# Row-sum inverses by 32x32 transposes, and one query projection with its rope in each pass of an attention and mixture-of-experts kernel

### What does this kernel compute?

```python
q, k = _rope(heads(x @ Wq)), _rope(heads(x @ Wk))       # four query heads share a key and value head
scores = (einsum('bhsd,bhtd->bhst', q, k) + alibi) / sqrt(64)
scores = where(causal, 30 * tanh(scores / 30), -inf)
probs  = softmax(scores)
ctx    = einsum('bhst,bhtd->bhsd', probs, v)
y      = ctx @ Wo + bo
x = x + layernorm(y);  x = x + layernorm(moe(layernorm(x)))
```

### Which lines change?

- `inverse_sums`: a transpose of each 32x32 block of the sums, which are alike in the 64 partitions of a head, puts 16 columns in place of 512; these are inverted, and a transpose of the broadcast columns puts the inverses back.
- `normalise` keeps the scaling of the context; the split has a function of its own, `split_context`.
- The second half of the next round's query projection goes from behind unit 8 of the first pass to behind unit 1 of the second, and its rope with it, ahead of `add_out`. The first half stays behind unit 6 of the first pass. In such a second pass the two output projections go from behind units 1 and 4 to behind units 3 and 6.
- `diagonal_sums` of the first pass: the first ahead of the rope's products, the second between products and parts, the third behind them. In the second pass the first stands ahead of `add_out`.
- GpSimd makes the sums of the first 512 queries in two parts, behind units 1 and 2.
- SyncE's program is not changed.

```diff
-        RS = EO[1][:, 0, :]
+        RS, TS = EO[1][:, 0, :], EO[1][:, 1, :]
...
+                spread = more and p == 1
-                if v == 1 and before:
+                if v == (3 if spread else 1) and before:
                     if b == 0 and p == 1:
                         pe.wait_ge(wo_ready, g + 1)
                     project_out(m - 2, 1 - p, projections)
                 if v == 3:
                     row_sums(n, p, 0)
-                if v == (3 if hoisted else 4) and before:
+                if v == (3 if hoisted else 6 if spread else 4) and before:
                     project_out(m - 1, 1 - p, projections)
-                if more and p == 0 and v in (6, 8):
-                    if b == B - 1 and v == 6:
+                if more and (p, v) in ((0, 6), (1, 1)):
+                    if b == B - 1 and p == 0:
                         pe.wait_ge(wq_ready, g + 2)
-                    if before:
-                        pe.wait_ge(y_added, m)
-                    queries(n + 1, (b + 1) % B, v // 8)
+                    if before and (p == 0 or not first or b > 0):
+                        pe.wait_ge(y_added, m - 2 * p)
+                    queries(n + 1, (b + 1) % B, p)
...
-            def first_chunk_sums(n, p):
+            def first_chunk_sums(n, p, part):
...
-                dve.reciprocal(RS, SUM).then_inc(sums_read, 1)
+                squares = TS.rearrange("p (s j) -> p s j", j=32)
+                dve.transpose(TS, SUM).then_inc(sums_read, 1)
+                dve.wait_ge(sums_read, m + 1)
+                own.add(dve.reciprocal(squares[:, :, 0], squares[:, :, 0]))
+                own.wait()
+                own.add(dve.transpose(RS.rearrange("p (s j) -> p s j", j=32), squares[:, :, 0:1].broadcast_to([P, CH // 32, 32])))
...
                         if before:
                             inverse_sums(m - 1)
+                            normalise(m - 1, 1)
+                            if more and p == 1:
+                                rope_products(i + 1, 1, [(rope_done, i + 1)])
+                                rope_parts(i + 1, 1)
                             add_out(m - 2, b if p == 1 else 1 - b, 0)
-                            normalise(m - 1, 1)
+                            split_context(m - 1, 1)
...
                         inverse_sums(m)
...
+                            normalise(m, 0)
+                            if p == 1:
+                                diagonal_sums(n, p, 0)
+                            if before:
+                                add_out(m - 1, b if p == 1 else 1 - b, 1)
+                        split_context(m, 0)
...
-                        i = NPROJ + 2 * n + 2
+                        if early or p == 0:
+                            diagonal_sums(n, p, 0)
                         if more and p == 0:
                             rope_products(i, 0, [(rope_done, i)])
+                        diagonal_sums(n, p, 1)
+                        if more and p == 0:
                             rope_parts(i, 0, [(qs_in[k], QT * (n + 1)) for k in range(2)]
                                        + ([(last_k_stored, 16 * 3)] if first and b == 0 else []))
-                        diagonal_sums(n, p, 0)
-                        if more and p == 0:
-                            rope_products(i + 1, 1, [(rope_done, i + 1)])
-                        diagonal_sums(n, p, 1)
                         diagonal_sums(n, p, 2)
-                        if more and p == 0:
-                            rope_parts(i + 1, 1)
```

More of the change, by code:

```diff
@@ L1039, in summed_add @@
                 pool.tensor_tensor(out, a, b, ALU.add).then_inc(pool_summed, 1)
-            def first_chunk_sums(n, p):
+            def first_chunk_sums(n, p, part):
                 u, m, done = PU * p, 4 * n + 2 * p, POOL_SUMS * (2 * n + p)
-                wait_apart(pool, mask_done, masked_count(n, u + 2), pool_passed)
-                if not isinstance(m, int) or m >= 2:
-                    wait_apart(pool, sums_done, m - 1, pool_passed)
-                else:
[L1047 to L1052, removed]
+                wait_apart(pool, mask_done, masked_count(n, u + 1 + part), pool_passed)
+                if part == 0:
+                    if not isinstance(m, int) or m >= 2:
+                        wait_apart(pool, sums_done, m - 1, pool_passed)
+                    else:
+                        pool.wait_ge(v_stored[1], 16)
+                    pool.tensor_copy(sum0[:, :, 0:P], by_head(u, 0, P)).then_inc(pool_summed, 1)
+                    summed_add(None, done, sum0[:, :, P:CH], by_head(u, P, CH), by_head(u + 1, 0, CH - P))
+                else:
+                    summed_add(2, done, sum0[:, :, 3 * P:CH], sum0[:, :, 3 * P:CH], by_head(u + 1, 3 * P, CH))
+                    summed_add(3, done, sum0[:, :, 2 * P:CH], sum0[:, :, 2 * P:CH],
+                               PR[:, (u + 2) % NP, 0:CH].rearrange("p (h s) -> p h s", h=2))
             def full_sums(n, u):
@@ L1073, in body @@
                             masked(n, u)
-                        if v == 2:
-                            first_chunk_sums(n, p)
+                        if v in (1, 2):
+                            first_chunk_sums(n, p, v - 1)
                         if v in (4, 5, 6):
@@ L1222, in inverse_sums @@
                     own.wait()
-                dve.reciprocal(RS, SUM).then_inc(sums_read, 1)
+                squares = TS.rearrange("p (s j) -> p s j", j=32)
[4 more added lines that the diff above has]
+                own.add(dve.transpose(RS.rearrange("p (s j) -> p s j", j=32), squares[:, :, 0:1].broadcast_to([P, CH // 32, 32])))
             def normalise(m, c):
-                dve.wait_ge(sums_read, m + 1)
+                own.wait()
                 dve.wait_ge(ctx_read, m + 1)
@@ L1230, in normalise, with split_context @@
                 own.add(dve.tensor_tensor(cx, cx, RS, ALU.mult))
+            def split_context(m, c):
                 own.wait()
@@ L1233, in normalise @@
                     dve.wait_ge(y_done, m)
-                src = cx.rearrange("p (t s) -> p t s", t=TPC)
+                src = CX[:, c, :].rearrange("p (t s) -> p t s", t=TPC)
                 own.add(dve.tensor_copy(CTh[:], src))
@@ L1363, in body @@
                         m = 4 * n + 2 * p
+                        i = NPROJ + 2 * n + 2
                         early = not more
@@ L1375, in body @@
                         inverse_sums(m)
[L1376 to L1383, removed]
+                        if early:
+                            if before:
+                                add_out(m - 1, b if p == 1 else 1 - b, 1)
+                            if p == 0:
+                                attention_stats(0)
+                            else:
+                                for half in range(2):
+                                    new_x_norm(0, half)
+                            normalise(m, 0)
+                        else:
+                            normalise(m, 0)
+                            if p == 1:
+                                diagonal_sums(n, p, 0)
+                            if before:
+                                add_out(m - 1, b if p == 1 else 1 - b, 1)
+                        split_context(m, 0)
                         if early and p == 0:
@@ L1390, in body @@
                                 transposed(NB // 2 + i, SD[:, i % 2, :])
-                        i = NPROJ + 2 * n + 2
+                        if early or p == 0:
+                            diagonal_sums(n, p, 0)
                         if more and p == 0:
                             rope_products(i, 0, [(rope_done, i)])
+                        diagonal_sums(n, p, 1)
+                        if more and p == 0:
                             rope_parts(i, 0, [(qs_in[k], QT * (n + 1)) for k in range(2)]
                                        + ([(last_k_stored, 16 * 3)] if first and b == 0 else []))
-                        diagonal_sums(n, p, 0)
-                        if more and p == 0:
-                            rope_products(i + 1, 1, [(rope_done, i + 1)])
-                        diagonal_sums(n, p, 1)
                         diagonal_sums(n, p, 2)
-                        if more and p == 0:
-                            rope_parts(i + 1, 1)
                         if early and p == 1:
                             router_read(0, SD[:, 0, :])
-            steps = B * (2 * 4 + 4 * 2)
+            steps = B * (2 * 4 + 4 * 4)
             body(0, first=True)
@@ L1417, in _ @@
             normalise(M - 1, 1)
+            split_context(M - 1, 1)
             add_out(M - 2, 1, 0)
```

### Where does the old version spend its time?

One profiled execution on the slowest core, in us unless ns is written; L12 is line 12 of the kernel. 1 busy time (PEld: TensorE's weight loads), 2 busy tenths in 40 slices (PEclk: granted clock), 3 DMA queues, 4 the chain that ended last, 5 costly groups with the idle time before them and its releaser, 6 DMA issues.

```text
span 1341.6 us, 20495 instructions
## 1 busy us (share of the span) xinstructions
PE 1257.7 (94%) x6448; PEld 819.6 (61%) x6448; DVE 1031.1 (77%) x1250; ACT 771.3 (57%) x976; POOL 644.8 (48%) x550
## 2 busy tenths in 40 slices
PE   5979999999999999999999999999877899999997
PEld 4745555555555555555555555554445788888886
DVE  7739797887978889788897888978988865455455
ACT  4465666767667676676756757666753544242333
POOL 2446555757657685575766668565551420000000
PEclk9989999999999999999999999999888999999998
DMA  4683341514315143251432505225111210000000
GB/s 159 232 269 88 87 93 42 135 35 99 85 48 133 29 104 78 55 133 22 112 72 61 133 16 118 65 62 118 41 55 36 83 36 17 0 0 16 0 16 16
DMA packets 56517, 100.67 MB, mean 75 GB/s; under 512 B 25449, under 2 KB 31977, under 8 KB 56073
## 3 DMA queue, kind: packets, MB, share of 16 engines
q1 hardware_dynamic: 56475, 100.14, 29.3%
HBM read 34.89 MB, written 14.81 MB: 37 GB/s over the span
## 4 chain that ended last, share of the span: by engine, by line
PE 70%; DVE 18%; issue 6%; SPq 2%; DMA 1%; ACT 1%; DVEq 0%; POOL 0%; ACTq 0%
PE PS L456 24%; PE PS L587 17%; PE PS L568 10%; PE PS L569 8%; PE PS L715 6%; PE PS L604 4%; DVE ts L1171 3%; DVE EO L1170 2%; DVE EO L1223 1%; DVE sum L1254 1%; DVE stats L1124 1%; SPq L365 1%; DVE EO L1178 1%; DVE yacc L1281 1%; DVE ST L1186 1%
## 5 line engine op out<-in xcount | busy, mean ns | idle before, releaser
L870 ACT ACTIVATE PR<-PS 128x1024 f32<-128x1024 f32 (+1 forms) x320 | 300.1, 938 | 240.6 <-PE PS L569 104.7
L587 PE MATMUL PS<-PR,VS 128*64 128x512 f32 (+3 forms) x1536 | 322.1, 512 | 1.7 <-ACT CX L884 1.7
L890 ACT ACTIVATE PR<-PR 128x1024 f32<-128x1024 f32 (+1 forms) x320 | 311.0, 972 | 0.0
L568 PE MATMUL PS<-QSa,KKa 128*128 128x512 f32 (+3 forms) x768 | 284.2, 378 | 8.4 <-ACT PR L870 6.9
L1223 DVE RECIPROCAL EO<-PS 128x512 f32<-128x512 f32 x64 | 214.5, 3351 | 90.7 <-PE PS L604 70.7
L1030 POOL TENSOR_SCALAR_AFFINE_SELECT PR<-PR 128x256 f32<-128x256 f32 x256 | 157.3, 636 | 258.5 <-ACT PR L890 258.5
L569 PE MATMUL PS<-QSb,KKb 68*128 68x512 f32 (+3 forms) x768 | 256.7, 350 | 0.0
L568 PEld LDWEIGHTS PS<-QSa,KKa 128*128 128x128 f32 x768 | 147.2, 192 | 166.3 <-ACT PR L870 92.3
L456 PE MATMUL PS<-XTh,WF 128*128 (+1 forms) x528 | 178.9, 400 | 2.1 <-DVE yacc L1434 1.8
L1039 POOL TENSOR_TENSOR sumf<-sumf,PR 128x1024 f32<-128x1024 f32 x64 | 157.0, 2453 | 10.6 <-POOL sumf L1039 8.6
L569 PEld LDWEIGHTS PS<-QSb,KKb 68*128 68x128 f32 x768 | 147.8, 192 | 10.0
(11 more groups left out here) (134 smaller groups left out, 2064.9 us busy)
## 6 DMA issues: line engine op xcount, KB each, us to landing
QSa<-ST SPq DMA_DIRECT2D x256, 128.0 KB, 2.4
QSb<-ST SPq DMA_DIRECT2D x128, 128.0 KB, 2.5
KKa<-ks_scratch SPq DMA_DIRECT2D x64, 128.0 KB
WFr<-in_wf SPq DMA_DIRECT2D x17, 384.0 KB, 3.0
ks_scratch<-ST SPq DMA_DIRECT2D x6, 1024.0 KB, 4.2
v_scratch<-V SPq DMA_DIRECT2D x2, 2048.0 KB, 8.0
KKb<-ks_scratch SPq DMA_DIRECT2D x32, 128.0 KB
VS<-v_scratch SPq DMA_DIRECT2D x16, 256.0 KB, 3.3
```

Source lines behind the costliest of these rows:

```text
L568: pe.matmul(dst, KKa[b][:, keys], QSa[:, 2 * p + hh, q], start=True, stop=False)
L587: mm = pe.matmul(CTX[DH * hh:DH * (hh + 1), s0 % CH:s0 % CH + w], VS[b][:, t, :], PR[:, u % NP, col:col + w], start=v in CHUNK_START, stop ...
L870: act.activation(PR[:, u % NP, 0:w], SC[:, u % 2, 0:w], ACT.Tanh, scale=1.0 / (CAP * DH ** 0.5)).then_inc(tanh_done, 1)
L890: act.activation(PR[:, u % NP, 0:w], PR[:, u % NP, 0:w], ACT.Exp, scale=CAP).then_inc(exp_done, 1)
```

### How fast was the old version?

| what | value |
|---|---|
| time, median of 3 runs | 1341.61 us (1340.22 to 1343.06) |
| the profiled execution: time, span | 1343.3 us, 1341.6 us |
| mean granted TensorE clock | 0.982 of full speed |
| busy: TensorE, VectorE, ScalarE, GpSimd | 1257.7 (94%), 1031.1 (77%), 771.3 (57%), 644.8 us (48%) |
| VectorE `RECIPROCAL`, 128x512, x64 | 214.5 us, 3351 ns each |
| transfers of `ST` to `QSa`, 128 KB each | 2.4 us from issue to landing |

### What was predicted before the run?

TensorE was taken to bound the attention stage; 15 rounds of 5.3 us stall less 0.7 us shorter wait give 69 us, less about 4 for inverses: +65 us, so 1405 us, range 1380 to 1430.

### Did it help?

New time over old: 1.1275, so slower.

The changed kernel takes 1513.7 us (median of 4 runs, 1512.9 to 1514.4) against 1342.3 before: 171 us more, a ratio of 1.1275 (95% interval 1.1253 to 1.1297). The direction was forecast; the size was not, for 1405 us with a range to 1430 was predicted.

The account below looks back on a forecast made before the run.

Parts of the forecast that it names:

- The direction: Whole kernel: predicted slower, with chance 0.92; same 0.03, faster 0.05.
- The path: Second pass, from row sums: projection ends at 6.2 us, rope 12.2, queries moved 21.6; TensorE wants them at 16.25.
- The wait for the diagonal sum: TensorE's wait for VectorE's last diagonal sum, each round of two passes: falls from 1.3 to about 0.6 us.
- The inverses: VectorE's shorter inverses, in the last round and at the end: save about 4 us.
- First term: VectorE's rope of the second query projection, moved into the second pass: takes 6.0 us, ending 12.2 us after row sums.
- the very number predicted: TensorE's stall for moved queries at the next round's first scores: about 5.3 us in each of 15 rounds.
- Second term: Clock after TensorE's stall: the prediction has no term for it, only about 5.3 us of stall in each of 15 rounds.
- 15 x (5.3 - 0.7) less 4: Whole kernel: stall less shorter diagonal-sum wait over 15 rounds, 69 us, less about 4 for inverses: +65 us.

### Why the prediction had the direction and not the size

Forecast were 65 us more, 1405 us; measured were 171 more, 1514 us.

**Main cause: the late move of the queries, with what a stall does to the clock.** The change puts the second query projection and its rope (VectorE's rotation of the projected queries) into the second pass, but the transfers that bring the queries to TensorE still wait for both ropes. Before, they were complete 2 us ahead of the first scores of the next round; after, TensorE idles 9.4 us there in every round and then works at half clock for a while. With the move alone cut in two, so that its first part no longer waits for the second rope, the kernel took 1367 us instead of 1514, 147 us less; with the projection and its rope put back it took 1362.

**The path was read rightly.** The prediction counted from the row sums of the second pass: projection finished at 6.2 us, TensorE at the next round's scores at 16.25. The trace after has 6.2 and 16.5. The wait for the diagonal sum was to fall from 1.3 to about 0.6 us a round; it fell to 0.6. The inverses were to give about 4 us; alone, they gave 6.9.

**First term mis-sized: the rope.** The prediction took 6.0 us for the second rope, from a place where GpSimd makes no additions; it took 9.9 us. In its new place GpSimd adds 512 columns for each of two heads, three times on end, and the cast and the subtraction that end the rope took 2.77 and 3.27 us instead of 0.69 and 1.23. With these additions cut to 16 columns both were back at 0.69 and 1.23, the stall was 5.3 us, the very number predicted, and the kernel took 1439 us. Each slow operation ended about its own time after the addition that it had met: the cast 0.55 us after the first (534.63 to 535.18), the subtraction 1.09 us after the second (537.40 to 538.49), as if it had stood still until then; that this is what happens was not tested further. The trace before had the warning: in timelines of VectorE and GpSimd there, the subtraction for the split of the context, 0.77 us elsewhere, stands beside the same additions.

```profile
525.30 2.75 DVE L1237 TENSOR_TENSOR CTl<-CX,CTh 128x512 fp32r<-128x512 f32 x1
```

```profile
524.97 2.53 POOL L1039 TENSOR_TENSOR sumf<-PR 128x1024 f32<-128x1024 f32 x1 [1.03 <-ACT PR L890]
```

The Trainium skill (GPSIMD Engine Reference, 8. Key points) says that GpSimd shares its SBUF interfaces with VectorE and contends with VectorE instructions of two SBUF inputs or in a two-port mode; the trace agrees, with 3.27 us for the subtraction, which has two SBUF inputs, and 1.21 us as ever for an addition with one input in PSUM that began while GpSimd's third addition ran. The cast has one SBUF input and took 2.77 us; whether it ran in a two-port mode no run here shows.

**Second term left out: the clock.** The prediction priced the stall as idle time only. In the kernel before the granted clock was 1.00 from 200 to 900 us, where no wait of TensorE was longer than 1.3 us. But that trace had a warning here too: behind a wait of 1.9 us in the last round the clock stood at 0.50 from 924 to 927 us, and the first product took 0.58 us instead of 0.39.

```profile
923.78 0.58 PE L456 MATMUL PS<-WOh,CTh 128*128 128x256 f32 x1 [1.87 <-DVE CTl L1237]
```

In the changed kernel, after 9.4 us without work the granted clock was 0.50, and the next 6.7 us of work would have taken 3.8 at full clock: 2.9 us a round. With the stall filled by 38 products whose results nobody reads, with the move as late and the same transfers, the clock stayed at 1.00 and the kernel took 1472 us, 41 less. The Trainium skill (TensorE: Matmul & The Clock Gate, Part 1, What's actually happening) puts it so: "the default state is throttled, and activity releases the throttle." The trace agrees: 0.50 on resuming, 1.00 again within 555 to 556 us.

**The sum as it came out.** A round grew from 56.3 to 68.3 us, by the first projections of two rounds that follow each other (chain of waits before and after; in the kernel before the first of the two began at 501.84).

```profile
558.12 3.01 PE PS L456 x12
```

```profile
511.08 3.01 PE PS L456 x12
...
579.37 3.01 PE PS L456 x12
```

Stall 9.4, clock 2.9, less 0.7 for the shorter wait: 11.6 us of these 12.0. Times 15 rounds that is 174 us; less 7 for the inverses, 167, of 171 measured. The prediction's 15 x (5.3 - 0.7) less 4 lacks 4.1 us of rope and 2.9 us of clock a round, 105 us in all.

**The gain that the change could have had is small.** Halving the cost of the inverse saved VectorE 100 us and the kernel 7, since TensorE bounds the stage and the one wait it had hangs on the diagonal sums, not on the inverse. With the projection and rope put back, the rest of the change made the kernel slower by 20 us, with a new wait of 2.2 us a round for the split of the context, behind which the clock fell to 0.50 in some rounds; how that divides between VectorE's new order and GpSimd's two pieces stays open.

### What carries over to other kernels?

When work is moved later, follow its result to the last reader, transfers included: a producer that another engine's unchanged program waits for carries that whole chain with it, and 2 us of slack are gone at once. Take an operation's time from a row with the same neighbours on GpSimd, not from its best row or its mean. And price a stall of TensorE in a stage that was hardly ever idle with the slow restart behind it: here 9.4 us of waiting cost 12.3.

### What did the runs show of the hardware that was not expected?

- A VectorE cast from SBUF to SBUF of 128x1024 took 2.77 us instead of 0.69 beside a GpSimd addition of 2.5 us, so four times as long, and ended 0.55 us after that addition.
- A wait of TensorE of 2.2 us left the granted clock at 1.00 in one round and was followed by 0.50 in the next (the second projection and its rope put back).
- A 32x32 transpose of 128x512 took 0.71 us, from PSUM as from SBUF, and a reciprocal of 16 columns 0.26 us, where the reciprocal of 512 columns took 3.35 us.
- 9 us of products in each of 15 rounds, whose results nobody reads, made the changed kernel 41 us faster.
